# Exponentials over three banks of PSUM instead of two, with cut score products and a new order of the first loads

## The diff under test

Scores are taken up in pairs of banks. Of three pairs, one is cut in halves, and each half joins one of the other two pairs: a group is three banks wide (one bank of one head, a middle bank with the cut halves of two heads, one bank of the other head) and ScalarE takes it in one exponential of 1536 columns. A round has 44 such groups and two of two banks. The four products of a wide group are issued in the order 512, 256, 512, 256 columns, alternating between the halves of the rows as the work adds up. The two products into the middle bank come from different halves of the rows; before the second of them the matrix engine waits for the end of the first (`half_ready`). PSUM holds two group buffers instead of three, SBUF six probability buffers of three banks instead of nine of two, and values run two groups behind instead of four. Value products are gathered in 36 units a round, 32 of two pairs and four of one, ordered over the four heads. At the start the weights' loads are issued before the rest of the first tokens, statistics of the third piece are split over two steps, and there are more warm-up transposes. The points in the last round at which the next stage's first work is put in are renumbered.

```diff
-FLAG_AT = 6
-PROJECT_AT = (12, 14, 22, 24)
-TURN_AT = (38, 48)
-WARM = 24
+FLAG_AT = 5
+PROJECT_AT = (9, 11, 15, 16)
+TURN_AT = (25, 30)
+WARM = 26
...
+def score_pairs():
+    out = []
+    for qt, banks in score_banks():
+        banks = [[item + (item[0] >= KPQ * qt,) for item in items] for items, _ in banks]
+        out += [(qt, banks[i:i + 2]) for i in range(0, len(banks), 2)]
+    return out
+def half_of(items, second):
+    out = []
+    for kb, h, q0, w, c, tri in items:
+        c0, c1 = max(c, second * QW // 2), min(c + w, (second + 1) * QW // 2)
+        if c0 < c1:
+            out.append((kb, h, q0 + c0 - c, c1 - c0, c0 - second * QW // 2, tri and c0 == c))
+    return out
+PAIRS_OF_BANKS = score_pairs()
+NTRIPLE = 22
 def score_groups():
+    def placed(p, items, col):
+        return [(p, (kb, h, q0, w, col + c, tri)) for kb, h, q0, w, c, tri in items]
+    def begins(p):
+        qt, (first, _) = PAIRS_OF_BANKS[p]
+        return first[0][0] == KPQ * qt
     groups = []
-    for qt, banks in score_banks():
-        assert len(banks) % 2 == 0
-        for i in range(0, len(banks), 2):
-            groups.append((qt, banks[i:i + 2], i == len(banks) - 2))
+    for t in range(NTRIPLE):
+        three = range(3 * t, 3 * t + 3)
+        cut = [p for p in (3 * t + 1, 3 * t + 2) if not begins(p)][0]
+        _, (low, high) = PAIRS_OF_BANKS[cut]
+        for second, p in enumerate(p for p in three if p != cut):
+            _, (first, last) = PAIRS_OF_BANKS[p]
+            groups.append((3, [placed(p, first, 0) + placed(cut, half_of(low, second), 3 * QW // 2),
+                               placed(cut, half_of(high, second), QW) + placed(p, last, 2 * QW)]))
+    for p in range(3 * NTRIPLE, len(PAIRS_OF_BANKS)):
+        _, (first, last) = PAIRS_OF_BANKS[p]
+        groups.append((2, [placed(p, first, 0), placed(p, last, QW)]))
     return groups
-def in_turn(banks):
-    out = []
-    for k in range(2):
-        for n, (items, _) in enumerate(banks):
-            out += [(n, item) for item in items[k:k + 1]]
+def in_step(queues):
+    queues, work, out = [list(q) for q in queues], [0] * len(queues), []
+    while any(queues):
+        n = min((work[n], n) for n in range(len(queues)) if queues[n])[1]
+        work[n] += queues[n][0][1][3]
+        out.append(queues[n].pop(0))
     return out
-GROUPS = score_groups()
+def value_units():
+    units = []
+    for qt in reversed(range(NQT)):
+        mine = [p for p, pair in enumerate(PAIRS_OF_BANKS) if pair[0] == qt]
+        cuts = [mine[0:2], mine[2:4], mine[4:5]] + [mine[p:p + 2] for p in range(5, len(mine), 2)]
+        units += [(qt, cut, n == 0, n == len(cuts) - 1) for n, cut in enumerate(cuts)]
+    return units
+GROUPS = [(size, in_step(rows)) for size, rows in score_groups()]
+UNITS = value_units()
 NGR = len(GROUPS)
-NPB = 9
-NSB = 3
-LAG = 4
-assert NGR % 2 == 0
-HAS_TRI = [any(tri for _, tri in banks) for _, banks, _ in GROUPS]
+NUN = len(UNITS)
+NPB = 6
+NSB = 2
+LAG = 2
+assert NGR % 2 == 0 and NPB % 2 == 0
+PIECES = [[(i, (n, item)) for i, (_, products) in enumerate(GROUPS) for n, item in products if n in cut]
+          for _, cut, _, _ in UNITS]
+UNIT_GROUP = [max(i for i, _ in pieces) for pieces in PIECES]
+GROUP_UNIT = [max(k for k, pieces in enumerate(PIECES) if any(i == n for n, _ in pieces)) for i in range(NGR)]
...
-        g.probs = [work(f"probs{i}", [P, 2 * QW]) for i in range(NPB)]
+        g.probs = [work(f"probs{i}", [P, 3 * QW]) for i in range(NPB)]
...
         sp.dma_start(X[:, 0:1], xv[piece_of(0), :, 0:1]).then_inc(x_first, 16)
-        sp.dma_start(X[:, 1:TG], xv[piece_of(0), :, 1:TG]).then_inc(x_in[0], 16)
         load_w(0, wq)
         load_w(1, wk)
+        sp.dma_start(X[:, 1:TG], xv[piece_of(0), :, 1:TG]).then_inc(x_in[0], 16)
         load_w(2, wv)
...
             if n == 1:
                 factors(1)
+                dve.wait_ge(x_in[2], 16)
+                stats(2, 0)
+                stats(2, 1)
             if n == 2:
-                some_stats(2, 0, TG, x_in[2])
+                stats(2, 2)
+                stats(2, 3)
+                aggregate(2)
             if n == 3:
...
             if n == 0:
+                warm_up(pe, 8)
                 turn_x(pe, 1)
...
-    p_s = [g.psum[:, 2 * QW * i:2 * QW * (i + 1)] for i in range(NSB)]
+    p_s = [g.psum[:, 3 * QW * i:3 * QW * (i + 1)] for i in range(NSB)]
...
+        def units_of(n):
+            return n // NGR * NUN + GROUP_UNIT[n % NGR] + 1 if n >= 0 else 0
         def body(u):
-            for i, (qt, banks, ends) in enumerate(GROUPS):
-                n = len(banks) * QW
+            for i, (size, _) in enumerate(GROUPS):
+                n = size * QW
                 act.wait_ge(scores_ready, at(u, NGR, i + 1))
-                act.wait_ge(probs_used, at(u, NGR, i + 1))
+                wait(act, probs_used, units_of(u * NGR + i - NPB))
                 nc.scalar.activation(probs[turn_of(u, i, NPB)][:, 0:n], p_s[turn_of(u, i, NSB)][:, 0:n],
                                      ACT.Exp).then_inc(probs_ready, 1)
         for u in range(NU):
             body(u)
     def tensor(pe):
-        pe.nop().then_inc(probs_used, NPB)
         def scores(u, i):
-            qt, banks, _ = GROUPS[i]
             for piece in range(NQT):
                 if i == FIRST[piece]:
                     pe.wait_ge(k_in[piece], at(u, NDMA, NDMA))
-            if i == 0 or GROUPS[i - 1][0] != qt:
-                pe.wait_ge(q_in[qt], at(u, NDMA, NDMA))
+            for qt in range(NQT):
+                if i == QFIRST[qt]:
+                    pe.wait_ge(q_in[qt], at(u, NDMA, NDMA))
             pe.wait_ge(probs_ready, at(u, NGR, i + 1))
-            for n, (kb, h, q0, w, c) in in_turn(banks):
+            size, products = GROUPS[i]
+            middle = [(p, item) for p, item in products if size == 3 and item[4] // QW == 1]
+            uppers = sum(item[1] % 2 for _, item in middle)
+            assert all(item[1] % 2 for _, item in middle[:uppers])
+            for p, (kb, h, q0, w, c, tri) in products:
+                qt = PAIRS_OF_BANKS[p][0]
                 rows = slice((h % 2) * PARTS, (h % 2 + 1) * PARTS)
-                ins = pe.matmul(p_s[turn_of(u, i, NSB)][:, n * QW + c:n * QW + c + w],
+                k = middle.index((p, (kb, h, q0, w, c, tri))) if (p, (kb, h, q0, w, c, tri)) in middle else None
+                if k is not None and k == uppers:
+                    pe.wait_ge(half_ready, at(u, 2 * NTRIPLE, i + 1))
+                ins = pe.matmul(p_s[turn_of(u, i, NSB)][:, c:c + w],
                                 KT[rows, h // 2, kb * P:(kb + 1) * P],
                                 QT[rows, h // 2, qt * QW + q0:qt * QW + q0 + w],
                                 start=True, stop=True)
+                if k is not None and k == uppers - 1:
+                    ins.then_inc(half_ready, 1)
             ins.then_inc(scores_ready, 1)
-        def values(u, i, last=False):
-            qt, banks, ends = GROUPS[i]
+        def values(u, unit):
+            qt, cut, begins, _ = UNITS[unit]
             order = NQT - 1 - qt
-            if i == 0 or GROUPS[i - 1][0] != qt:
+            i = UNIT_GROUP[unit]
+            if begins:
                 pe.wait_ge(o_copied, at(u, NQT, order + 1))
-                if last and order == 1:
+                if u == 0 and unit == 0:
+                    pe.wait_ge(prepared.lo_ready, prepared.n)
+                if u == END and order == 1:
                     pe.wait_ge(y_used, 2)
-                if last and order == 2:
+                if u == END and order == 2:
                     pe.wait_ge(xs_ready, 4)
             if qt == NQT - 1:
-                piece = min(kb for items, _ in banks for kb, *_ in items) // KPQ
+                piece = min(item[0] for _, (_, item) in PIECES[unit]) // KPQ
                 pe.wait_ge(v_in[piece], at(u, 16, 16))
             pe.wait_ge(probs_ready, at(u, NGR, i + 1 + NSB))
-            if HAS_TRI[i]:
-                pe.wait_ge(masked, at(u, NMASK, sum(HAS_TRI[:i + 1])))
-            for n, (items, _) in enumerate(banks):
-                for kb, h, q0, w, c in items:
-                    ins = pe.matmul(p_o[order % 2][h * STRIP:(h + 1) * STRIP, q0:q0 + w],
-                                    V[:, kb, h, :], probs[turn_of(u, i, NPB)][:, n * QW + c:n * QW + c + w],
-                                    start=(kb == KPQ * qt), stop=(kb == (0 if qt else 3)),
-                                    skip_group_check=True)
+            cuts = [group for group, (_, item) in PIECES[unit] if item[5]]
+            if cuts:
+                pe.wait_ge(masked, at(u, NMASK, sum(HAS_TRI[:max(cuts) + 1])))
+            for group, (kb, h, q0, w, c, _) in by_heads(unit):
+                ins = pe.matmul(p_o[order % 2][h * STRIP:(h + 1) * STRIP, q0:q0 + w],
+                                V[:, kb, h, :], probs[turn_of(u, group, NPB)][:, c:c + w],
```

(89 more changed lines are left out.)

## The computation

```python
h = layernorm(x)                                   # also inside each half
q, k, v = heads(h @ Wq), heads(h @ Wk), heads(h @ Wv)      # [2, 16, 2048, 16]
q, k = rope(rmsnorm(q, qw)), rope(rmsnorm(k, kw))
p = softmax(causal(q @ k.T / sqrt(16)))
x = x + layernorm((p @ v) @ Wo)
f = silu(x_n @ w1.T * s1) * (x_n @ w2.T * s2)              # x_n = layernorm(x)
f = gelu(f @ h1.T * sh1)
f = gelu(f @ h2.T * sh2)
out = x + layernorm(f @ w3.T * s3)
```

## The kernel as it stood

| | us |
|---|---|
| time of three runs: median (lowest to highest) | 1309.12 (1308.79 to 1310.63) |
| the profiled execution: own time, span in the trace | 1312.32, 1310.6 |
| matrix engine (PE) busy in the span | 1289.5 (98%) |
| ScalarE (ACT) busy in the span | 745.6 (57%) |
| 544 exponentials (L1141), busy | 499.6 |
| value products (L1182), score products (L1159), busy | 305.1, 231.3 |
| mean granted clock of the matrix engine | 0.991 |

### Its profile

The page is one execution under the profiler, slowest core; times in us unless marked ns, Lnnn a source line. Parts: engine busy times, 40 slices in busy tenths (PEclk is TensorE's granted clock), DMA queues, the critical chain, the costliest instruction groups (busy, mean ns, idle before and its releaser), DMA issues.

```text
span 1310.6 us, 23294 instructions
## 1 busy us (share of the span) xinstructions
PE 1289.5 (98%) x7522; PEld 814.8 (62%) x7522; DVE 760.7 (58%) x1459; ACT 745.6 (57%) x987; POOL 187.0 (14%) x336
## 2 busy tenths in 40 slices
PE   7999999999999999999999999999999999999996
PEld 5665333333333333333788888888888888888885
DVE  5998174747373744345763846728557375483733
ACT  4767999999999999999422212213222122221311
POOL 3667030303131211122000000000000000000000
PEclk8998999999999999999999999999999999999999
DMA  5579744444454444330120100201102001020000
GB/s 189 199 250 269 247 122 126 123 127 127 115 141 125 129 122 116 106 101 5 42 57 1 51 15 1 63 0 48 16 0 64 0 32 32 0 59 5 17 1 19
DMA packets 96405, 106.81 MB, mean 82 GB/s; under 512 B 43584, under 2 KB 57792, under 8 KB 94912
## 3 DMA queue, kind: packets, MB, share of 16 engines
q1 hardware_dynamic: 95744, 105.59, 28.3%
q10 hardware_dynamic: 576, 0.15, 0.0%
HBM read 68.45 MB, written 33.55 MB: 78 GB/s over the span
## 4 chain that ended last, share of the span: by engine, by line
PE 87%; DVE 6%; SPq 3%; issue 2%; DMA 1%; ACT 0%; DVEq 0%; ACTq 0%
PE psum L1620 49%; PE psum L1182 21%; PE psum L1159 15%; PE psum L1317 2%; SPq L718 2%; DVE ra L683 1%; SPq L422 1%; DMA qk_parts<-lo 1%; DVE lo L586 1%; DVE rb L685 1%; DVE ms L611 1%; DMA W<-wk 1%; DVE den L1236 1%; DVE g_stats L530 1%; DVE ri L617 0%
## 5 line engine op out<-in xcount | busy, mean ns | idle before, releaser
L1141 ACT ACTIVATE probs<-psum 128x1024 f32<-128x1024 f32 x544 | 499.6, 1288 | 3.7 <-PE psum L1159 3.5
L1182 PE MATMUL psum<-probs,V 128*32 128x512 f32 (+3 forms) x2560 | 305.1, 540 | 0.0
L1159 PEld LDWEIGHTS psum<-QT,KT 64*128 64x128 f32 x1280 | 108.7, 186 | 237.3 <-ACT probs L1141 192.0
L1698 ACT ACTIVATE temp<-psum,S_scales 128x512 f32<-128x512 f32 x128 | 86.6, 688 | 269.7 <-PE psum L1620 249.3
L1620 PE MATMUL psum<-ha_s,Wr 128*128 128x512 f32 x1024 | 235.1, 391 | 0.0
L1159 PE MATMUL psum<-QT,KT 64*128 64x512 f32 (+3 forms) x1280 | 231.3, 435 | 3.3 <-ACTq L1134 1.6
L1620 PE MATMUL psum<-hb_s,Wr 128*128 128x512 f32 x1024 | 233.4, 389 | 0.0
L1620 PEld LDWEIGHTS psum<-ha_s,Wr 128*128 128x128 f32 x1024 | 192.2, 188 | 40.1
L1620 PEld LDWEIGHTS psum<-hb_s,Wr 128*128 128x128 f32 x1024 | 192.2, 188 | 39.9
L1111 POOL TENSOR_SCALAR_AFFINE_SELECT probs<-probs 128x256 f32<-128x256 f32 x256 | 105.4, 432 | 368.4 <-ACT probs L1141 367.3
L1718 DVE CAST ha_s<-temp 128x512 fp32r<-128x512 f32 x128 | 54.7, 427 | 145.5 <-ACT temp L1698 143.3
(11 more groups left out here) (103 smaller groups left out, 885.2 us busy)
## 6 DMA issues: line engine op xcount, KB each, us to landing
KT<-qk_parts SPq DMA_DIRECT2D x256, 64.0 KB, 2.7
QT<-qk_parts SPq DMA_DIRECT2D x256, 64.0 KB, 2.4
staged<-wffn SPq DMA_DIRECT2D x11, 1024.0 KB, 5.5
v_all<-vst SPq DMA_DIRECT2D x8, 1024.0 KB, 5.2
qk_parts<-hi SPq DMA_DIRECT2D x16, 512.0 KB, 5.0
qk_parts<-lo SPq DMA_DIRECT2D x16, 512.0 KB, 6.1
V<-v_all SPq DMA_DIRECT2D x32, 256.0 KB, 3.2
x_in<-x SPq DMA_DIRECT2D x9, 512.0 KB, 3.9
```

The costliest lines, as they stand in the source:

```text
L1141: nc.scalar.activation(probs[turn_of(u, i, NPB)][:, 0:n], p_s[turn_of(u, i, NSB)][:, 0:n], ACT.Exp).then_inc(probs_ready, 1)
L1159: ins = pe.matmul(p_s[turn_of(u, i, NSB)][:, n * QW + c:n * QW + c + w], KT[rows, h // 2, kb * P:(kb + 1) * P], QT[rows, h // 2, qt * QW + ...
L1182: ins = pe.matmul(p_o[order % 2][h * STRIP:(h + 1) * STRIP, q0:q0 + w], V[:, kb, h, :], probs[turn_of(u, i, NPB)][:, n * QW + c:n * QW + c ...
L1698: nc.scalar.activation(dst, bank[n % NBK][:], ACT.Gelu, scale=S[:, layer, m:m + 1]).then_inc(h23_ready, 1)
```

## Expected

ScalarE was taken as the bound before, the matrix engine after the change, at 61.0 us a round: 1309 less 11 us over eight rounds, less 1 us at the start, gives 1297 us, between 1280 and 1314.

## Measured

Run time went up by 7.1%.

The changed kernel takes 1403.95 us (median of four runs, 1394.51 to 1411.26) against 1309.51 us: a ratio of 1.071, 95% interval 1.067 to 1.074. It is 94 us slower; the prediction was 1297 us.

The account below looks back on a forecast made before the run.

Parts of the forecast that it names:

- ScalarE bounds the attention, the matrix engine is close behind.: In the attention ScalarE has no gap, 1.834 us per two exponentials; the matrix engine needs 1.64 us.
- Three banks at once save 0.15 us of fixed time per exponential that goes, 26 us in all.: ScalarE in the attention: 22 fixed shares of 0.15 us go, 3.3 us a round, leaving 59.1 us.
- A score set of the wide groups takes about 0.57 us, so the matrix engine needs 59.9 us a round.: Matrix engine in the attention: 46 score sets take 26.2 us, values 33.7 us, together 59.9 us a round.
- If the new wait leaves a set at 0.65 us, the time is about 1318 us.: Strongest way to slower: the matrix engine's own wait keeps sets at 0.65 us or more, 63.6 us a round.
- Two buffers and uneven sets cost little,: Attention round: two buffers instead of three and sets of uneven length raise 59.9 us to 61.0 us.
- The start gains about 1.5 us, less the warm-up.: First projection waits 3.18 us for weights; sending them ahead of most tokens gives about 1.5 us, less added warm-up.

## Afterwards

### Why the prediction was wrong

The changed kernel takes 1403.95 us instead of 1309.51; 1297 us was forecast, faster. The main cause is the wait that the change adds: in each of 44 wide groups a round (groups of three banks), the matrix engine waits for the end of a product that it has itself just issued, because two products from different halves of its rows share one bank of PSUM. With the same cut products laid so that no bank is shared between the halves, and the wait gone, the kernel took 1346.88 us. So 57 of the 94 us are the wait's. Some 10 of the 57 come by way of the clock: at a mean clock of 0.993 the changed kernel took 1394.51 us, 48 above 1346.88.

A score set below is the score products that the matrix engine issues together for one wide group, a value set the value products between two of them. Point by point:

- *ScalarE bounds the attention, the matrix engine is close behind.* Right: before, ScalarE was idle 0.9 us of its stretch, and the matrix engine needed 1.64 us of each 1.834.
- *Three banks at once save 0.15 us of fixed time per exponential that goes, 26 us in all.* Wrong in size. The 0.15 us came from the lengths of two copies. In a stream the exponentials start 0.903 us apart at 1024 columns (median) and 1.331 us at 1536 (the closest tenth), so a column costs 0.836 ns and the fixed share is 0.047 us. With 22 exponentials fewer in each of eight rounds that is 22 x 8 x 0.047 = 8 us for ScalarE at most. The Trainium skill, page "ScalarE: Activation LUTs", section "Rules for kernel authors", budgets, where latency is tight, about 0.3 us for each ACTIVATE whose bias is a pointer operand, and about 0.83 ns for an element. The trace agrees on the element, at 0.836 ns; the 0.3 us is no measure for these exponentials, which are given no bias and follow one another at a fixed share of 0.047 us.
- *A score set of the wide groups takes about 0.57 us, so the matrix engine needs 59.9 us a round.* This is the step that failed. The set took 0.87 us, from the first of its weight loads to the first of the values. Of the 0.30 us that were missing, 0.10 came from taking the set to shrink with its columns: without the wait it took 0.67 us. The other 0.20 is the new wait, which the sum put at nothing. In the same sum of 34 value sets (33.7 us) and 46 score sets, 33.7 + 46 x 0.87 = 73.7 us; the round measured 72.7, against 62.3 before, as two sets in a row took only 0.78 us each.
- *If the new wait leaves a set at 0.65 us, the time is about 1318 us.* The right mechanism was named as the way to a slower time, but at 0.65 us it was given no cost above a set without a wait. Without it a set of three products of 512 columns takes 0.67 us, so even the free set does not shrink with its columns, and 46 sets replace 34: 64.5 us a round against 62.3, 18 us over eight rounds. With the next point this is why three whole banks to a group, without the wait, still took 1344.38 us, 33 us over the kernel before.
- *Two buffers and uneven sets cost little,* 1.1 us a round. Right in the main: without the wait the matrix engine, then 64.4 us busy in a round of 66.2, stood idle 1.8 us a round, some 14 us over the attention, most of it ended by an exponential. So the buffers and the uneven sets can account for 14 of the 33 us at most. A run with more buffers was not made, so how much of the 14 they would give back is open.
- *The start gains about 1.5 us, less the warm-up.* The projection's wait of 3.18 us for the weights is gone, and the first exponential starts at 122.2 us instead of 124.8. With the old start it began at 123.5 us in another kernel, so the gain is some 1 to 3 us; what each change at the start gives was not taken apart.
- *Not in the prediction: the clock.* The first three rounds lost 12.5 us, each with a stretch at the 1.2 GHz level, about 11 us more than before.

Why the wait is so long was tested too. The four products of a set have 512, 256, 512 and 256 columns; the fourth waits for the second. It was released 0.565 us after the set's start, though the product that it waits for has a record that ends after 0.38 us; the product of 512 columns issued ahead of it ends after 0.50 us. (The trace models the ends of products; the releases are measured.) With the 256 columns issued first the release came after 0.44 us and the kernel took 1364.58 us. That fits an engine that reports its products in the order of issue, also across the two halves of its rows, so that a wait is paid up to the longest product ahead, and it does not fit a fixed delay. The Trainium skill, page "TensorE: Matmul & The Clock Gate", section "The mechanism", in the list "What overlaps and what doesn't", states that products start and end in program order; the trace agrees, with 0.565 against 0.44 us.

That the wait cannot just be left out is stated by the Trainium skill, page "TensorEngine Tiling (Array Packing)", section "Gotcha 1: PSUM Pressure": different row tiles cannot access one bank at the same time. No run here shows it, since none was made without either the wait or another layout.

The same price shows in the other layout: a needless wait between the two score groups of the kernel before, nothing else, made it 1393.61 us from 1310.97, three buffers and all. There the four score products of two groups, together, grew from 0.79 to 1.10 us, so with 0.99 us of values 2.09 us pass where two exponentials need 1.834.

### What to carry to other kernels

Before merging instructions to save a fixed cost, read that cost from the distance of starts in a full stream, not from the length of lone instructions. A wait of the matrix engine for its own product is a hole in an engine that works in order: price it from the last product ahead of it to the first behind, per group, and look for a layout in which both products of a bank come from one half of the rows (57 us here). If such a wait must stay, issue the product waited for ahead of longer ones (39 us here).

### What the hardware showed beside

The own wait can also cost the clock. With each middle bank filled by one whole product and no wait, the kernel ran at a mean granted clock of 0.992; the same kernel with a wait before each last score product ran at 0.833, in one execution: through the attention, stretches of 20 to 123 us at the 1.2 GHz level took turns with stretches of 10 to 55 us at 2.4 GHz, though products were recorded as running for 52.69 of the 55 us before one such fall. The Trainium skill, page "TensorE: Matmul & The Clock Gate", section "A second HAM failure mode: psum-queue depth-cycling", tells of a clock that swings between its two levels because the engine idles briefly and often between groups of products. This run agrees in the swing; of idle time it shows 2.3 us in those 55. That the needless wait in the kernel before left its clock at 0.992 shows that a wait alone does not bring the fall about; what separates the two was not tried.

A score set costs much the same for three products of 512 columns (0.67 us) as for four (0.65 us).
